# Another schedule of row sums and row loads in a graph block with 8192 nodes

### What is the reference?

```python
h = jnp.maximum(_layernorm(x, axis=-1), 0.0)

deg = jnp.clip(adj.sum(axis=1), 1.0)          # the row sums of this study
dis = deg ** (-0.5)
adj_norm = dis[:, None] * adj * dis[None, :]
diffusion = adj_norm @ h - h
norms = jnp.maximum(jnp.linalg.norm(h, axis=-1), 1e-08)
sim = h @ h.T / (norms[:, None] * norms[None, :])
attn = jax.nn.softmax(beta * sim * adj, axis=1)
out = x + diffusion + jax.nn.sigmoid(alpha) * (attn @ h - h)
```

### Which lines change?

Only the plan of the first stage differs; the operations are the same. A position is a unit's number, and `base` is a block's first one. `plan_loads` names the four units at which GpSimd issues a chunk's loads, `plan_sums(k, whole, halved)` the units at which ScalarE counts two rows (`whole`) and at which GpSimd halves four rows (`halved`).

In an off-diagonal block that follows another one (f > 0), all halvings come four units earlier, and the loads of the four coming chunks start at base+5, 15, 21 and 28 in place of base+8, 16, 24 and 32. In an off-diagonal block that follows a diagonal one (f = 0), ScalarE counts the lower half of the first chunk at its first eight units, the later halvings are four units earlier, and the loads start at base+8, 15, 21 and 28. In a diagonal block with g > 0 the first chunk's four halvings come before the block, and the second chunk is halved whole, without ScalarE. In the first block (g = 0) ScalarE counts no rows any more: the second chunk has eight halvings, at units 12 to 16, 18, 20 and 22, and the loads of the fifth chunk go from units 16 to 19 to units 23 to 26. In all there are 232 halvings in place of 228, and 96 counted rows in place of 112.

```diff
@@ off-diagonal block @@
-            for of in range(4):
-                plan_loads(k + 3 + of, range(base + 8 + 8 * of, base + 12 + 8 * of))
-                plan_sums(k + of, [], range(base + 8 * of, base + 8 + 8 * of))
+            late = 3 if f == 0 else 0
+            for of, pos in enumerate((5 + late, 15, 21, 28)):
+                plan_loads(k + 3 + of, range(base + pos, base + pos + 4))
+            plan_sums(k, range(base, base + 8) if f == 0 else (), range(base if f == 0 else base - 4, base + 4))
+            for of in range(1, 4):
+                plan_sums(k + of, [], range(base - 4 + 8 * of, base + 4 + 8 * of))
@@ diagonal block @@
             if g == 0:
                 plan_loads(2, [1, 2, 3, 4])
             plan_loads(k + 3, [base + 12, base + 13, base + 14, base + 15])
-            plan_loads(k + 4, [base + 16, base + 17, base + 18, base + 19])
-            plan_sums(k, range(base - 8, base) if g else (), range(base + (8 if g else 4), base + 12))
-            plan_sums(k + 1, range(base + 8, base + 16), range(base + 12, base + 16))
+            if g == 0:
+                plan_loads(k + 4, [base + 23, base + 24, base + 25, base + 26])
+                plan_sums(k, (), range(base + 4, base + 12))
+                plan_sums(k + 1, (), [*range(base + 12, base + 16), base + 16, base + 18, base + 20, base + 22])
+            else:
+                plan_loads(k + 4, [base + 16, base + 17, base + 18, base + 19])
+                plan_sums(k, range(base - 8, base), range(base - 4, base))
+                plan_sums(k + 1, (), range(base + 8, base + 16))
```

### What did one profiled run look like?

How to read it: one execution, slowest core, us unless ns; L and a number is a source line. 1 busy time by engine, 2 the same in 40 slices (tenths; PEclk the granted TensorE clock), 3 DMA queues, 4 the chain that set the end, 5 groups by cost and what they waited for, 6 DMA issues and landing times. The chain is left out here.

```text
span 1849.5 us, 48115 instructions
## 1 busy us (share of the span) xinstructions
PE 1764.4 (95%) x20042; PEld 1494.1 (81%) x20042; DVE 1198.9 (65%) x1774; ACT 977.4 (53%) x1513; POOL 1136.6 (61%) x1110
## 2 busy tenths in 40 slices
PE   6789999999999999999999999999999999999999
PEld 4567887778887888778887888788778888888888
DVE  5568877778888887778888878787669611011111
ACT  6667678876666678866665666568773000000000
POOL 8788898777888788777877888778660300000000
PEclk9899999999999999999999999999999999999999
DMA  9994777794987777795977788896347454445520
GB/s 138 159 144 109 127 104 97 98 149 111 132 105 127 126 104 92 105 139 113 131 100 116 127 114 118 139 124 70 115 161 273 171 176 179 175 167 202 186 103 12
DMA packets 177946, 242.18 MB, mean 131 GB/s; under 512 B 24004, under 2 KB 147140, under 8 KB 173636
## 3 DMA queue, kind: packets, MB, share of 16 engines
q0 software_dynamic: 141440, 67.12, 45.6%
q1 hardware_dynamic: 30148, 158.87, 23.1%
q10 hardware_dynamic: 6144, 13.11, 2.5%
HBM read 364.90 MB, written 75.50 MB: 238 GB/s over the span
## 5 line engine op out<-in xcount | busy, mean ns | idle before, releaser
L567 POOL TENSOR_TENSOR arena<-arena 128x1024 f32<-128x1024 f32 x224 | 530.5, 2368 | 185.5 <-DVE arena L987 185.1
L725 ACT ACTIVATE banks<-banks,consts 128x512 f32<-128x512 f32 (+1 forms) x512 | 406.8, 795 | 344.3 <-PE banks L1216 303.5
L987 DVE SCALAR_TENSOR_TENSOR arena<-banks,consts,arena 128x512 f16<-128x512 f32 x448 | 358.5, 800 | 110.8 <-ACT arena L739 110.3
L1247 PE MATMUL banks<-h,arena 128*128 128x129 f16 x2304 | 407.7, 221 | 11.6 <-POOL arena L573 9.8
L1249 PE MATMUL banks<-hlo,arena 128*128 128x128 f16 x2304 | 407.0, 220 | 0.0
L1250 PE MATMUL banks<-h,arena 128*128 128x129 f16 x2304 | 406.9, 221 | 0.0
L739 ACT ACTIVATE arena<-banks,consts 128x512 f16<-128x512 f32 x448 | 379.1, 846 | 16.4 <-POOL arena L567 1.6
L1014 DVE TENSOR_TENSOR arena<-banks,arena 128x1024 f32<-128x1024 f32 x224 | 271.0, 1210 | 103.7 <-issue 98.1
L1268 PE MATMUL banks<-h,arena 128*128 128x129 f16 x1792 | 318.2, 222 | 5.0 <-issue 2.7
L1270 PE MATMUL banks<-h,arena 128*128 128x129 f16 x1792 | 318.1, 219 | 0.0
L1269 PE MATMUL banks<-hlo,arena 128*128 128x128 f16 x1792 | 318.0, 218 | 0.0
(11 more groups left out here) (148 smaller groups left out, 2744.3 us busy)
## 6 DMA issues: line engine op xcount, KB each, us to landing
at_scratch<-arena SPq DMA_DIRECT2D x128, 512.0 KB, 6.1
arena<-at_scratch SPq DMA_DIRECT2D x32, 2048.0 KB, 9.0
arena<-adj_in_dram POOLq DMA_DIRECT2D x120, 512.0 KB, 14.0
arena<-at_scratch SPq DMA_DIRECT2D x24, 512.0 KB, 8.7
arena<-adj_in_dram POOLq DMA_DIRECT2D x16, 256.0 KB, 19.3
h_scratch<-asb SPq DMA_DIRECT2D x8, 512.0 KB, 8.4
arena<-h_scratch SPq DMA_DIRECT2D x8, 512.0 KB, 5.8
arena<-h_scratch ACTq DMA_DIRECT2D x8, 512.0 KB, 3.5
```

The lines of the kernel that those rows point to most:

```text
L567: nc.gpsimd.tensor_tensor(own_words[n % 3], words[n % 2], at8[F_OF[n] % 2][:, :, UNITS[n][1] % B], ALU.mult).then_inc(own_masked, 1)
L725: nc.scalar.activation(cos_at[SLOT[n]][:, of, :], cos_at[SLOT[n]][:, of, :], ACT.Exp, bias=ebias[:, 0:1], scale=ab[:, 1:2]).then_inc(exp_d ...
L987: nc.vector.scalar_tensor_tensor(out=w[:, :, 0], in0=cos_at[SLOT[n]][:, half, :], scalar=cneg, in1=w[:, :, 1], op0=ALU.add, op1=ALU.subtra ...
L1247: nc.tensor.matmul(acc_ps[:, bank, col:col + P + 1], head[:, of], h1[:, s, 0:P + 1], start=(first and t % 3 == 0), stop=False, skip_group_ ...
```

### How long did it take before?

| what | value |
|---|---|
| time, median of 3 | 1852.22 us (1851.18 to 1856.08) |
| time of the profiled execution | 1851.46 us |
| its span | 1849.5 us |
| TensorE busy | 1764.4 us (95%) |
| VectorE, GpSimd, ScalarE busy | 1198.9 us (65%), 1136.6 us (61%), 977.4 us (53%) |
| TensorE busy, first four of 40 slices of 46 us, in tenths | 6, 7, 8, 9 |
| every later slice | 9 (90% or more) |

### What happened to the run time?

Run time went down by 1.2%.

The changed kernel took 1828.09 us (median, 1827.74 to 1829.32) against 1851.70 us: ratio 0.9875, 95% interval 0.9857 to 0.9892.

What follows compares the result with a forecast made beforehand. The prediction took TensorE, busy 95% of the span, to bound the first stage; -9.6 (boundaries) - 6 (first block) + 4 (charges) - 2 (clock) gave about -14 us, so 1838 us, range 1829 to 1848.

Steps and rivals of the forecast that it cites:

- TensorE pays for waits of other engines at these boundaries: At three boundaries between off-diagonal blocks, TensorE idles 3.7, 3.5 and 2.4 us behind VectorE's load waits; removing them gains 9.6 us.
- Which chunk was late: At the three boundaries, the chunk needed at base-1, loaded at units 24 to 27 of the block before; issued three units earlier.
- the term: At the three off-diagonal boundaries, TensorE's waits were to vanish, a gain of 9.6 us.
- What a removed wait is worth: Boundaries and first block: removed TensorE idle time counted as 9.6 and about 6 us, with 2 us for clock separately.
- a clock that no longer falls: In the first stage, a gain of 2 us for clock that no longer dips.
- the sum: Whole kernel: -9.6 - 6 + 4 - 2, about -14 us.
- The first block: ScalarE's counts stop 5.2 us for the second chunk, TensorE loses 7.2 us; without those counts about 6 us is gained.
- The charge of 4 us: Cost of GpSimd's extra halvings near 100 to 150 us and ScalarE's counts on first units after a diagonal block.
- The loss that was feared: Fifth chunk lands late at unit 30, and ScalarE's counts delay heads some 5 us at three block starts: 1859 us.

### Why the forecast had the direction right and the size wrong

The main cause of the 23.6 us is one transfer at each of three boundaries between off-diagonal blocks. The third chunk of the coming block was issued at its units 0 to 3 and transposed first at unit 6; its last quarter was issued 14.7 us before the wait for it ended, and VectorE stood idle 3.4 to 4.5 us for it. With these loads alone issued four units earlier, on top of moved row sums that by themselves took 1854.1 us against 1851.0 us, the kernel took 1837.5 us against 1852.8 us; with the whole change but these loads in their old place it took 1847.6 us. Each way they are worth about 18 us. From the kernel before to the changed one they give less, 16.0 us: 14.2 in the 16 units behind the three boundaries and 1.8 at the start of two diagonal blocks. The difference is in large part the clock: the three stretches together took 249.1 us before, where the clock did not fall at the second boundary, and 252.7 us with the sums moved alone, where it did (0.79 over 16 us there); after, they took 234.9 us.

- **That TensorE pays for waits of other engines at these boundaries: right.** TensorE's three waits of 3.7, 3.5 and 2.4 us went to nothing, as forecast, 9.6 us. It paid because VectorE works in order: the transposition that waited stood ahead of the mask and of the tail of the words. The Trainium skill, "TensorE: Matmul & The Clock Gate", section "Architectural detail: the array is 16× 32×32, not 1× 128×128", calls ScalarE's and VectorE's queues strictly first in, first out. The trace agrees, with the mask starting at 598.88 us, right after the transposition that had waited 4.08 us.
- **Which chunk was late: wrong.** The forecast named the chunk that is needed one unit before the block begins, with its loads three units earlier. With that chunk's loads alone moved, VectorE still waited 10.1 us in three waits, and the kernel took 1855.6 us against 1851.0 us. The wait stood seven units into the block, so it belonged to the chunk that is transposed at unit 6; the unit's number was there to be read in the trace of the kernel before. That the term came out right in size was luck: the change moves both chunks' loads.
- **What a removed wait is worth: mis-sized, and this is the step that failed.** The forecast counted waits, 9.6 us at the boundaries and 6 us in the first block less a charge of 4 us, and gave only 2 us, without working them out, for a clock that no longer falls. TensorE's busy time for the same 20042 matmuls fell by 7.9 us, from 1764.4 to 1756.5 us, and its idle time by 14.7 us where 11.6 us were forecast. So of the 9.0 us that the sum fell short of the spans, 5.9 are clock and 3.1 idle time. The clock gave most at the boundaries (4.6 us), then in units 8 to 24 (2.6 us) and in the last stage (1.7 us); other units took some of it back. The three boundaries gave back 14.2 us for 9.6 us of idle time: units 112 to 128 took 84.8 us against 78.3 us without a wait, 6.5 us for an idle time of 3.7 us. From 594 to 610 us the granted clock was 0.79 before, 1.00 in the stretch that answers to it after; (1 - 0.79) x 16 us is 3.4 us of clock, of which a part fell in idle time. Between 599 and 606 us it was 0.51, the lower of the two levels, 1.2 GHz in place of 2.4. The Trainium skill, "TensorE: Matmul & The Clock Gate", section "HAM oscillation — how this bites in real kernels", describes matmul groups that wait for transfers and then run at the lower level, at an extra cost of half the time spent there. The trace agrees in kind, though here TensorE waited for VectorE and only that for the transfer: 6.5 us for 3.7 us of idling are 2.8 us more, within half of these seven microseconds.
- **The first block: right in its reason, but part of its size is clock.** Forecast were 6 us, most of a wait of 7.2 us that TensorE had behind ScalarE's stop in its row counts. Units 8 to 16 took 46.7 us in place of 54.5, 7.8 us less. In units 8 to 24 TensorE's idle time fell by 4.4 us only, since shorter waits were left, and 2.6 us came from the clock, 0.92 in place of 0.89. The reason held: with the counts of ScalarE left in place but two units later, TensorE's wait of 7.2 us went too and the kernel took 1847.0 us against 1851.0 us; with the change to the first block alone it took 1846.2 us.
- **The charge of 4 us for GpSimd's eight halvings in the first block and for ScalarE's counts behind a diagonal block: about right in size, at 3.0 us.** Units 16 to 24, with GpSimd's additional halvings, took 0.8 us more, and units 24 to 40 2.2 us more, the latter also in the run that moved row sums behind the first block only. The first units after the later diagonal blocks cost nothing (38.46 us for units 80 to 88 before and after). What of the 2.2 us is ScalarE's counting was not separated.
- **Left out of the sum.** The other units gave 1.8 us; 0.9 us in each of two diagonal blocks' first eight units, where GpSimd no longer issues loads: 26.1 us before, 25.2 us after, 25.2 us with the row sums and these last loads alone moved, and 26.1 us again, in both, with only these loads put back. And 1.7 us came after the first stage, where the change does nothing (below).

With the measured terms the sum is -9.6 for the idle time at the boundaries, -4.6 for the clock there, -7.8 for units 8 to 16, +3.0 of charges, -1.8 and -1.7: -22.5 us, against 22.6 us between the two profiled spans.

The loss that was feared, a late fifth chunk at unit 30, showed as a wait of 2.7 us when the first block alone was changed, and not in the whole change; why it is missing there was not separated.

### What carries over to other kernels?

Find the unit in which a wait ends, and from the unit the transfer, before saying which load is late: neighbours in a plan look alike. In an engine that works in order, a step that may wait for a transfer is placed where the transfer is sure to have landed; moving ScalarE's counts by two units was worth nearly as much as taking them away (1847.0 us against 1846.2 us). To move a load, first move the use that keeps its buffer. A wait that TensorE bears is priced with what follows it: here 9.6 us of idling at three places cost 14.2 us, as the clock stayed lower after two of them.

### What was not expected of the hardware?

Whether the clock falls behind a wait of the same length differed from case to case. After the wait of 3.5 us near 1010 us the kernel before kept 1.00 for the next microseconds, and after 2.4 us near 1170 us it had 0.89 over the stretch of 16 us. Near the start of the last stage TensorE waits the same 2.8 us before and after, and these are eight microseconds that begin in the last one of the wait, before and then after:

```profile
PE banks L1299 <- DVE counts L1119: 2.8, 1, 2.8
...
1437.00:1445.00 8.00, 7.28 (x51) 5.99 (x52) 4.75 (x6) 0.00 (x0) 6.07 (x3) 0.79 0.55 231
```

```profile
PE banks L1307 <- DVE counts L1127: 2.8, 1, 2.8
...
1416.00:1424.00 8.00, 7.14 (x65) 6.47 (x66) 4.74 (x6) 0.00 (x0) 5.92 (x3) 1.00 0.55 231
```

The clock was 0.79 before and 1.00 after, with 51 and 65 matmuls in the same time. That is the 1.7 us behind unit 280, in a stage whose instructions the change does not touch; it is no merit of the new schedule as far as these runs show. From unit 280 to the end it took 489.1 us before and 487.4 us after, and of the six other kernels three took the one time and three the other, with the loads of the boundaries in their old place among both.
